# Gated cross product, experts and attention: the keys' layout and the fp8 prologue moved to other engines

## The diff under test

- Keys: ScalarE orders the context's features once in float32 (`kperm`), TensorE transposes it into PSUM, ScalarE casts the high part, TensorE subtracts it in PSUM with a negated identity, and so for the middle and low parts. Six DMA transfers from SBUF to SBUF put the parts into the 96 rows of `kst`, a seventh the ones. The 128 transposes of bf16 parts and their 16 copies are gone.
- The mask is loaded as one row and enters PSUM through a matmul with one row; the context's bias is no longer added to x on GpSimd.
- The first normalization runs on ScalarE, and the largest absolute value is taken of its result. ScalarE makes bf16 copies of the scaled values, VectorE makes the magic numbers of x and the context from them in one instruction, adds them in fused operations, and TensorE subtracts x's magic number while it transposes. GpSimd rounds nothing any more.
- W1's load waits for the four first residuals.
- 24 matmuls of 128 x 512 on the identity, whose results nobody reads, stand between the norm transposes and around the routing (`idle_turns`).

```diff
+        ident_n = sbuf("ident_n", [P, P], BF16)
...
+            magic = before_blocks.enter_context(nc.sbuf_tensor("magic", [P, B, 2, C * S], BF16))
+            kperm = before_blocks.enter_context(nc.sbuf_tensor("kperm", [P, T, D], F32))[:]
+            mask_row = before_blocks.enter_context(nc.sbuf_tensor("mask_row", [1, B, D], F32))[:]
+            mask_scale = before_blocks.enter_context(nc.sbuf_tensor("mask_scale", [1, P], F32))[:]
+            table_first = before_blocks.enter_context(nc.sbuf_tensor("table_first", [P, 1], F32))
...
-        parts = sbuf("parts", [P, T * H * KS], BF16)
-        krow = parts[:].rearrange("p (t h r) -> p t h r", t=T, h=H)
-        kpart = krow[:, :, :, 0:KQ].rearrange("p t h (k d) -> p t h k d", k=6)
-        qpart = parts[:, 0:2 * TB * H * KQ].rearrange("p (a t h k d) -> p a t h k d", a=2, t=TB, h=H, k=6)
-        prob = parts[:, 2 * TB * H * KQ:2 * TB * H * KQ + NPROB * 2 * (S + P)].bitcast(F32).rearrange("p (a s) -> p a s", a=NPROB)
+        qparts = sbuf("qparts", [P, 2 * TB * H * KQ], BF16)
+        qpart = qparts[:].rearrange("p (a t h k d) -> p a t h k d", a=2, t=TB, h=H, k=6)
+        ones_rows = qparts[0:3 * 32, 0:C * S]
+        prob = sbuf("prob", [P, NPROB, S + P])
+        kpart = prob[:].rearrange("p a s -> p (a s)").bitcast(BF16).rearrange("p (k c s) -> p k c s", k=3, c=C)
         kst = sbuf("kst", [P, H, B * S], BF16)
-        spare, at = kst[:].rearrange("p h s -> p (h s)").bitcast(F32), [0]
-        def early_place(*shape):
-            n = shape[0] * shape[1]
-            at[0] += n
-            return spare[:, at[0] - n:at[0]].rearrange("p (a b) -> p a b", a=shape[0])
...
-        def key_bank(i):
-            return (2 if i < KEYS_ROUTER else 0) + i % 2
+        key_ps = PS[:, 2:6, :].rearrange("p (n c) s -> p n c s", c=C)
+        def half_keys(a, n):
+            return a[:, :, TB * S * n:TB * S * (n + 1)]
+        def key_at(h):
+            return C * (h % HC) + h // HC
...
-            sp.dma_start(bias_s, mask.rearrange("b o d -> o b d").broadcast_to((P, B, D))).then_inc(in_mask, 16)
+            sp.dma_start(mask_row, mask.rearrange("b o d -> o b d")).then_inc(in_mask, 16)
...
-            sp.wait_ge(xn_done, B)
-            sp.wait_ge(xb_done, B)
+            sp.wait_ge(rows_one, 1)
+            sp.dma_start(kst[KQ:KS, :, :], ones_rows).then_inc(ones_in, 16)
+            for part, groups in enumerate(((0, 3, 5), (1, 4), (2,))):
+                sp.wait_ge((kh_done, km_done, kl_done)[part], 2)
+                for k in groups:
+                    sp.dma_start(kst[HD * k:HD * (k + 1), :, :], kpart[:, part, :, :]).then_inc(key_in, 16)
+            sp.wait_ge(x1_done, B)
...
-            def key_rest(n):
-                v = slice(half * n, half * (n + 1))
-                pool.wait_ge(kh_done, n + 1)
-                nc.gpsimd.tensor_tensor(heads(krest)[:, v], heads(cx[:])[:, v], kv[:, v, 0, :], ALU.subtract).then_inc(krest_done, 1)
-            pool.wait_ge(stats[0], 1)
...
             for b in range(B):
-                add_bias(b)
+                inverse_std(0, b)
             for b in range(B):
-                round_ctx(b)
-                if b == 2:
-                    inverse_std(1, 0)
-            for b in range(1, B):
                 inverse_std(1, b)
-            nc.gpsimd.memset(krow[:, :, :, KQ:KS].rearrange("p t h r -> p (t h) r"), 1.0).then_inc(kl_done, 1)
...
-            kv = kpart.rearrange("p t h k d -> p (t h) k d")
-            half = T * H // 2
-            for b in range(B):
-                act.wait_ge(in_ctx[b], 16)
-            for n in range(2):
...
+            act.wait_ge(consts, 1)
+            nc.scalar.copy(table_first[:], ident[:, 0:1])
             def ln_apply(src, stage, b):
                 act.wait_ge(rstd_done[stage], b + 1)
                 for t in range(TB * b, TB * (b + 1)):
...
                                                 scale=rstd[:, stage, t:t + 1])
                 return last
+            def key_order(b):
+                act.wait_ge(in_ctx[b], 16)
+                nc.scalar.copy(tiles(kperm, b).rearrange("p t (c d h) -> p (t c) h d", c=C, h=HC),
+                               tiles(cx, b).rearrange("p t (c h d) -> p (t c) h d", c=C, h=HC)).then_inc(kperm_done, 1)
+            def key_cast(part, n):
+                ready, made = ((kT_ps, kh_done), (krest_ps, km_done), (klow_ps, kl_done))[part]
+                act.wait_ge(ready, n + 1)
+                nc.scalar.copy(half_keys(kpart[:, part, :, :], n), key_ps[:, n, :, :]).then_inc(made, 1)
+            def two_casts(b):
+                if b == 0:
+                    act.wait_ge(fscale_done, 1)
+                nc.scalar.activation(magic[:, b, 0, :], flat(tiles(xn, b)), ACT.Copy, scale=fscale[:, 0:1]).then_inc(rounded_x, 1)
+                nc.scalar.activation(magic[:, b, 1, :], flat(tiles(cx, b)), ACT.Copy, scale=fscale[:, 1:2]).then_inc(rounded_c, 1)
+            ln_apply(x0, 0, 0).then_inc(xn_done, 1)
+            key_order(0)
+            key_order(1)
+            ln_apply(x0, 0, 1).then_inc(xn_done, 1)
+            key_order(2)
+            key_order(3)
+            ln_apply(x0, 0, 2).then_inc(xn_done, 1)
+            key_cast(0, 0)
+            key_cast(0, 1)
+            ln_apply(x0, 0, 3).then_inc(xn_done, 1)
+            key_cast(1, 0)
+            key_cast(1, 1)
+            act.wait_ge(in_g, 32)
+            nc.scalar.activation(tg[:], tg[:], ACT.Tanh).then_inc(tanh_done, 1)
             def qxT_copy(b):
                 act.wait_ge(qxT_ps, b + 1)
-                nc.scalar.copy(qxT[:, b, :, :].rearrange("p c s -> p (c s)"), PSB[:, b % 2, 0:C * S]).then_inc(qxT_done, 1)
+                nc.scalar.copy(qxT[:, b, :, :].rearrange("p c s -> p (c s)"), PS[:, b % 2, :]).then_inc(qxT_done, 1)
             def yT_copy(b):
                 act.wait_ge(yT_ps, b + 1)
                 nc.scalar.copy(yT[:, :, S * b:S * (b + 1)], PS[:, 6 + b % 2, :].rearrange("p (c s) -> p c s", c=C)).then_inc(yT_done, 1)
-            def key_copy(i):
-                t, half = divmod(i, 2)
-                act.wait_ge(kT_ps, i + 1)
-                nc.scalar.copy(kst[0:KS, 8 * half:8 * half + 8, P * t:P * (t + 1)],
-                               PSB[0:KS, key_bank(i), :].rearrange("k (h s) -> k h s", h=8)).then_inc(kst_done_a, 1)
...
+            two_casts(0)
+            key_cast(2, 0)
+            two_casts(1)
+            key_cast(2, 1)
             qxT_copy(0)
-            scale(3)
+            two_casts(2)
             qxT_copy(1)
-            for k in (3, 5):
-                nc.scalar.copy(kv[:, :, k, :], heads(cx[:]))
-            act.wait_ge(krest_done, 2)
-            nc.scalar.copy(kv[:, :, 1, :], heads(krest))
+            two_casts(3)
             qxT_copy(2)
-            nc.scalar.copy(kv[:, :, 4, :], heads(krest)).then_inc(km_done, 1)
             ln_apply(x1, 1, 0).then_inc(y_done, 1)
             qxT_copy(3)
             yT_copy(0)
...
                 yT_copy(b)
             act.wait_ge(xatt_ps, B)
             nc.scalar.copy(vaug[:, :, :, 0:HD].rearrange("p t h d -> p (t h) d"), heads(cx[:])).then_inc(vaug_done, 1)
-            key_copy(4)
-            key_copy(5)
             act.wait_ge(route_top, 1)
             nc.scalar.activation(rt_e, rt_d, ACT.Exp).then_inc(route_exp, 1)
-            key_copy(6)
-            key_copy(7)
...
+            def largest_x(b):
+                dve.wait_ge(xn_done, b + 1)
+                return nc.vector.tensor_reduce(amaxs[:, 0, b:b + 1], tiles(xn, b), AX.XY, ALU.max, apply_absolute_value=True)
+            def largest_ctx(b):
+                dve.wait_ge(in_ctx[b], 16)
+                return nc.vector.tensor_reduce(amaxs[:, 1, b:b + 1], tiles(cx, b), AX.XY, ALU.max, apply_absolute_value=True)
             for b in range(B):
                 dve.wait_ge(in_x[b], 16)
-                for t in range(TB * b, TB * (b + 1)):
-                    nc.vector.bn_stats(bn[:, t, :], x0[:, t, :])
-                nc.vector.tensor_reduce(xmax[:, 0, TB * b:TB * (b + 1)], tiles(x0, b), AX.X, ALU.max)
-                last = nc.vector.tensor_reduce(xmax[:, 1, TB * b:TB * (b + 1)], tiles(x0, b), AX.X, ALU.min)
-            link(last)
-            ln_finish(0, 0, T)
+                ln_stats(x0, 0, b)
+                if b >= 1:
+                    largest_x(b - 1)
             for b in range(B):
-                dve.wait_ge(in_ctx[b], 16)
-                last = nc.vector.tensor_reduce(amaxc[:, b:b + 1], tiles(cx, b), AX.XY, ALU.max, apply_absolute_value=True)
-            link(last)
-            nc.vector.tensor_reduce(amaxp[:, 1:2], amaxc[:], AX.X, ALU.max)
-            nc.vector.tensor_tensor(xmax[:, 0, :], xmax[:, 0, :], mv[:, 0, :, 0], ALU.subtract)
...
+                largest_ctx(b)
+            link(largest_x(B - 1))
+            nc.vector.tensor_reduce(amaxp[:], amaxs[:], AX.X, ALU.max).then_inc(amax_part, 1)
             dve.wait_ge(amax_row, 1)
```

(185 more changed lines are left out.)

62 lines of the change are left out of this document (11 added, 51 removed).

## The program it belongs to

```python
def quant(v):                       # fp8 e4m3, one scale for the whole tensor
    scale = 448.0 / max(abs(v).max(), 1e-12)
    return float8_e4m3fn(clip(v * scale, -448, 448)) / scale

# stage 1: cross product in fp8
x = x + tanh(g_xattn[0]) * (quant(layernorm(x)) @ quant(ctx) + mask)      # mask: (4, 1, 256)
# stage 2: mixture, one choice of 2 of 8 experts for a whole sequence
y = layernorm(x)
p = softmax(y.reshape(4, -1) @ switch_w.T + switch_b); gate, top = top_k(p, 2)
o = sum over the 2 picked: gate * (gelu(y_heads @ w1[top].T + b1[top]) @ w2[top].T + b2[top])
x = x + tanh(g_ffn[0]) * ((y + o) @ w3.T + b3)
# stage 3: causal attention, 16 heads of 16, softmax over keys
q = layernorm(x); k = v = ctx
x = x + tanh(g_xattn[1]) * attention(q, k, v)
# stage 4: 1024 hidden units, per token 4 of 16 blocks are kept
z = layernorm(x)
x = x + tanh(g_ffn[1]) * ((gelu(z @ W1.T) * block_mask(top_k(softmax(z @ Wr.T + br), 4))) @ W2.T)
```

## Baseline

| | before |
|---|---|
| median of 3 runs | 244.61 us |
| the profiled execution | 242.08 us, its span 240.0 us |
| busy: TensorE / VectorE / ScalarE / GpSimd | 169.4 / 162.2 / 118.8 / 118.7 us |
| scales ready (end of the write of `fscale`) | 26.7 us |
| last statistics after the first residual | 52.5 us |
| routing's last matmul ends | 63.9 us |
| first expert block written | 69.8 us |

### Profiler output for the unedited kernel

The page is one execution under the profiler, slowest core; times in us unless marked ns, Lnnn a source line. Parts: engine busy times, 40 slices in busy tenths (PEclk is TensorE's granted clock), DMA queues, the critical chain, the costliest instruction groups (busy, mean ns, idle before and its releaser), DMA issues.

```text
span 240.0 us, 4469 instructions
## 1 busy us (share of the span) xinstructions
PE 169.4 (71%) x1625; PEld 137.7 (57%) x1625; DVE 162.2 (68%) x423; ACT 118.8 (49%) x189; POOL 118.7 (49%) x171
## 2 busy tenths in 40 slices
PE   0000014447979989597797779797999799989994
PEld 0000002226858869375554556595879677978894
DVE  5999999993495555779782768784946633575411
ACT  0410548854575267757975956038363565431120
POOL 5089277759505135514667464067333754361242
PEclk9999999999999999979999999999999999999999
DMA  7792220000000400000000000000000000000001
GB/s 198 215 381 65 74 102 0 0 0 0 3 3 4 176 0 1 0 3 0 7 0 4 3 0 5 4 1 1 3 26 25 0 3 22 25 1 22 22 3 44
DMA packets 5668, 8.68 MB, mean 36 GB/s; under 512 B 1616, under 2 KB 5008, under 8 KB 5264
## 3 DMA queue, kind: packets, MB, share of 16 engines
q1 hardware_dynamic: 4496, 7.36, 9.3%
q10 hardware_dynamic: 1088, 1.05, 1.4%
q0 software_dynamic: 64, 0.00, 0.0%
HBM read 7.26 MB, written 1.05 MB: 35 GB/s over the span
## 4 chain that ended last, share of the span: by engine, by line
PE 47%; DVE 31%; issue 7%; ACT 7%; POOL 5%; DMA 2%; POOLq 0%; DVEq 0%; ACTq 0%
PE PS L1295 7%; PE PS L1288 7%; PE PS L1227 4%; PE PS L1070 3%; PE PS L1213 3%; PE PS L1125 3%; PE PS L1194 3%; PE PS L1191 3%; DVE negm L876 2%; PE PS L1261 2%; PE PS L1135 2%; PE PS L1115 2%; DVE xn L676 2%; POOL rstd L379 2%; PE PS L1154 2%
## 5 line engine op out<-in xcount | busy, mean ns | idle before, releaser
L488 POOL TENSOR_TENSOR g_l<-cx,g_h 128x256 fp32r<-128x256 f32 x32 | 23.7, 749 | 32.8 <-DVE g_h L968 32.8
L876 DVE TENSOR_REDUCE negm<-PS 128x2 f32<-128x512 f32 (+1 forms) x48 | 31.9, 685 | 9.6 <-PE PS L1194 8.9
L632 ACT ACTIVATE parts<-PS 128x384 f32<-128x384 f32 x64 | 28.1, 491 | 18.4 <-PE PS L1214 17.6
L353 POOL TENSOR_SCALAR_AFFINE_SELECT parts<-parts 128x256 f32<-128x256 f32 x64 | 25.0, 407 | 23.3 <-ACT parts L632 23.2
L645 ACT ACTIVATE cx<-PS 128x256 f32<-128x256 f32 x32 | 12.3, 384 | 38.1 <-PE PS L1288 30.5
L1295 PE MATMUL PS<-W_h,g_h 128*128 128x256 f32 x64 | 19.8, 310 | 2.7 <-ACT cx L645 2.4
L379 POOL TENSOR_TENSOR rstd<-vare,half_neg 128x2 f32<-128x2 f32 x12 | 10.7, 895 | 20.7 <-DVE vare L666 20.7
L968 DVE CAST g_h<-cx 128x256 fp32r<-128x256 f32 x32 | 10.9, 349 | 14.8 <-ACT cx L645 14.5
L1191 PE MATMUL PS<-caus_b,ident_b 128*128 128x256 bf16 (+1 forms) x48 | 15.2, 317 | 6.6 <-DVE negm L876 5.8
L1288 PE MATMUL PS<-wT_l,W_h 128*128 128x256 f32 x64 | 18.1, 282 | 0.0
L1288 PE MATMUL PS<-wT_h,W_h 128*128 128x256 f32 x64 | 18.0, 282 | 0.0
(11 more groups left out here) (198 smaller groups left out, 530.9 us busy)
## 6 DMA issues: line engine op xcount, KB each, us to landing
swT_s<-in_swT SPq DMA_DIRECT2D x1, 2048.0 KB, 9.0
x<-in_W1T SPq DMA_DIRECT2D x1, 1024.0 KB, 5.1
x<-in_W2T SPq DMA_DIRECT2D x1, 1024.0 KB, 4.8
out<-x SPq DMA_DIRECT2D x8, 128.0 KB, 1.8
x<-in_x ACTq DMA_DIRECT2D x2, 256.0 KB, 4.6
x<-in_x SPq DMA_DIRECT2D x2, 256.0 KB, 4.2
cx<-in_ctx SPq DMA_DIRECT2D x2, 256.0 KB, 6.4
cx<-in_ctx ACTq DMA_DIRECT2D x2, 256.0 KB, 6.6
```

The lines of the kernel that those rows point to most:

```text
L353: return nc.gpsimd.affine_select(out=ap, in_=ap, pattern=pattern, base=base, channel_multiplier=mul, compare_op=op, fill=fill)
L488: nc.gpsimd.tensor_tensor(g_l[:, m, :], gT[:, n % 2, :], g_h[:, m, :].bitcast(F32), ALU.subtract).then_inc(g_low, 1)
L632: nc.scalar.activation(prob[:, u % NPROB, :], PS[:, 3 + u % 2, 0:S + P], ACT.Exp, scale=ATT_SCALE).then_inc(exp_done, 1)
L876: nc.vector.tensor_reduce(to, PS[:, n % 2, :].rearrange("p (h k) -> p h k", k=keys), AX.X, ALU.max, negate=True).then_inc(max_done, 1)
```

## On the chip

Faster: a run takes 6.5% less time than it did.

The changed kernel took 230.38 us, the median of 4 runs (227.27 to 235.75), against 244.0 us for the kernel before beside it (242.54 to 245.31). The ratio is 0.9353 with a 95% interval of 0.9236 to 0.947, so 5 to 8% faster. The profiled execution took 227.27 us with a span of 225.2 us; it is the fastest of the four.

The account below looks back on a forecast made before the run. The prediction took the chain up to about 88 us to run mostly over VectorE. Savings of 5 + 5.5 + 4 + 3 = 17.5 us, less 1 returned, gave 244.6 - 16.5 = 228 us, range 222 to 236.

Parts of the forecast that it names:

- The sum: Whole kernel: 5 + 5.5 + 4 + 3 = 17.5 us saved, less 1 for what returns, so 16.5.
- The scales: Up to the fp8 scales: normalization moves from VectorE to ScalarE, scales near 21.5 us instead of 26.7, 5 saved.
- The rounds: Four rounding rounds: VectorE's 4.68 us per round becomes about 2.8, saving 7.5 us, less 2 given back.
- ScalarE's queue: ScalarE's fuller queue of casts, key casts and copies: 2 us given back from the rounds' 7.5 us saving.
- From there to the experts: Last residual's statistics to the experts: slowed inverse deviation and key transposes leave the chain, about 4 us saved.
- Among the experts: Expert blocks: 48 of 128 key transposes and most of VectorE's twelve key copies go, 3 us saved, the rest hidden.
- The rest shifts as it is: Rest of the kernel: moves earlier as it is, with no saving of its own.
- The way to slower: Routing and experts: TensorE at half clock doubles some 16 us, ScalarE's queue eats earlier gain; about 248 us, slower 0.03.
- The key transfers: Six DMA transfers of the key parts: said to have some 40 us of slack.

Follow-up runs that it names:

- the early identity matmuls: The changed kernel with 20 more identity matmuls of 128 x 512 in TensorE's waits before the rounds: 228.72 us, ratio 0.9349 against the kernel before.

## Review

### Why the prediction was right, and where it was off

The forecast was 228 us with a range of 222 to 236; measured were 230.38, with a ratio of 0.9353 [0.9236, 0.947].

**The main cause.** The kernel is faster because the serial stretch before the first row maximum of attention, which VectorE had mostly bound for its first 53 us, became 15.4 us shorter in the profiled executions (99.8 to 84.4 us); from there to the end nothing was gained. Two things are shown to make it shorter. One is the keys' work taken off VectorE, GpSimd and the path: with little but that left out of the kernel before, the mark came 7.0 us earlier. The other is that GpSimd is quiet beside VectorE: when eight additions on GpSimd were put back beside the changed kernel's rounds, VectorE's operations there took two to three times as long, its last statistics came 4.8 us later and the mark 5.8 us later, and the kernel took 233.76 us. The kernel before shows the same within one execution: its exponent mask took 1.48 us beside GpSimd's rounding and 0.42 us without it. The two overlap, since part of the keys' 7.0 us is GpSimd's too, so they do not simply add up.

**The sum.** Forecast was a saving of 16.5 us; the spans differ by 14.8 and the medians by 13.6. That it came so near is partly luck: the stretch up to the scales gave 1.7 us more than forecast, and the rounds 3.1 us less.

**The scales, forecast 5 us earlier.** They came 6.7 us earlier (26.7 to 20.0). The cause named was VectorE's normalization and some slow small reductions. It was only half the story: with the keys' work alone left out, the scales came 3.5 us earlier although VectorE had the same work, as its small operations over 8 columns shrank from 1.39 and 1.97 us to 0.42 and 1.24. GpSimd's subtractions had stretched them. The normalization's 2.55 us for a pair of tiles, counted as VectorE's own, was stretched too: the last pair took 0.73 us with GpSimd idle. No run took the normalization alone to ScalarE, so how the other 3.2 us divide stays open.

**The rounds, forecast 5.5 us saved.** This term was the mis-sized one: from the scales to the last statistics the changed kernel saves 2.4 us (25.8 to 23.4). The prediction put the round at about 2.8 us of VectorE and gave back 2 us for ScalarE's queue. VectorE's part was about right. Not reckoned with was TensorE, to which the change gave fp32 transposes, subtracting matmuls and four matmuls of the mask row. From 23.2 to 40 us it never rested, and the mask row alone took 7.7 us of that stretch. With these four left out the last normalization ended 2.2 us earlier. ScalarE's queue, named as the risk, was not the limit.

**From there to the experts, forecast 4 us.** It was 3.0 us up to the routing and 0.0 from there to the expert blocks. The inverse deviation fell from 2.67 us to 0.69 and the key transposes are gone, as forecast; the identity matmuls before the routing return 1.08 us on the chain, and 0.46 us were lost within the routing, where TensorE waited for its next instructions.

**Among the experts, forecast 3 us.** It was 3.3.

**The rest shifts as it is.** Yes, within 0.6 us (140.2 against 140.8).

**The way to slower, half clock from routing through experts.** It was a true threat, priced too high. Without the 24 identity matmuls the granted clock fell to 0.50 from 44 to 64 us and the first row maximum came 4.0 us later, not some 16. With them it stays at 1.00 in the profiled execution. So these matmuls, whose results nobody reads, hold about a quarter of its 15.4 us. Between the medians the difference is only 1.1 us (231.44 against 230.38).

**The key transfers, said to have some 40 us of slack.** They had about 32: DMA is nearly quiet from 50 us, and the first matmul that reads the transferred keys starts at 81.9. But they fill the DMA engines: W1 landed in 10.5 us instead of 5.1. No run shows that this cost time.

What stays open: the four runs of the changed kernel spread from 227.3 to 235.8 us with mean granted clocks of 0.982 down to 0.946, wider than the kernel before. With the mask matmuls left out, one profiled execution stood 4.49 us in the routing, waiting for instructions, and fell to half clock after it; with the key transfers also held back until the routing was over, four runs spread only from 225.2 to 227.7 us. That the spread comes from such gaps is likely and not shown.

### What to carry to other kernels

Before work is split between VectorE and GpSimd, look at the duration of the same operation with and without GpSimd beside it; where it doubles, GpSimd's share is paid for again on VectorE, and ScalarE, TensorE through PSUM or a DMA off the path took the work better here. When a serial stretch is taken from one engine, sum up what the engine that receives it does there, at the clock it will have: the next limit lies there. Where TensorE works in short bursts, try some matmuls without use between them and compare the granted clock: here 24 of them kept it at 1.00, and without them it fell to 0.50.

### What the runs showed of the hardware that was not expected

**TensorE can stay at its lower level while it is busy without a break.** With the early identity matmuls TensorE came into the rounds at full clock, fell to 0.50 at 24 us (a pause of 2.00 us lay just ahead) and stayed there from 28 to 40 us while it was busy 4.00 of every 4 us, a good part of that with the one-row matmuls of the mask. In the changed kernel the level rose only after the last of them; TensorE's timeline there:

```profile
32.42 3.78 PE L993 MATMUL PS<-mask_row,mask_scale 1*128 1x512 f32 x4
36.13 1.03 PE L1001 MATMUL PS<-vaug 128*128 128x256 bf16 x4
...
38.23 1.06 PE L1001 MATMUL PS<-vaug 128*128 128x256 bf16 x4
...
39.83 0.60 PE L1001 MATMUL PS<-vaug 128*128 128x256 bf16 x4
```

The same four cross matmuls take 1.03 and 1.06 us, then 0.60. With the mask matmuls left out and the key transfers held back, four of them took 0.60 us already at 30.1 us, although TensorE was less busy (11.7 of the 20 us from 20 to 40, against 18.0); after a pause of 3.11 us they took 1.06 us once more at 35.1 us, and 0.60 us at 36.7 us. Leaving out the one-row matmuls went with the earlier rise; why the level stayed low beside them is not shown.

**The granted clock in the profile can read 1.00 at the start of a kernel while the level is the lower one.** For the rows above, up to 39 us, the changed kernel's stretches show 1.00, yet these are the durations that come with 0.50 in the run with the early identity matmuls (four mask records 3.78 us in both). Compare the durations of one shape before trusting that number at the start of a kernel.

**TensorE can stand still in a row of matmuls because its instructions are not there yet.** Gaps of 0.46, 4.49 and 0.21 us were seen in the routing, in the changed kernel, without its mask matmuls and without its identity matmuls. In all three TensorE went on 1.46 to 1.51 us after a packet of 16 KB on the instruction queue had ended, and the place moved from the 102nd to the 110th and the 118th matmul as 8 and 16 records ahead of it were left out. In the three variants whose packet had ended before the routing began (at 44.8 to 45.8 us) there was no gap. The Trainium skill, "Runtime: NRT & Kernel Launch", section "Instruction fetch mechanics", says that each engine fetches its instructions in 16 KiB blocks through a DMA queue of its own and that the cost of a block's boundary is "mostly hidden". The traces agree on the blocks, and three of the six boundaries were hidden; the longest of the others cost 4.49 us. The packet came 6.3 us later with the key transfers in flight than with them held back, in one execution of each.
